# Joint attention pass: projection as a three-part product, dashes two groups ahead, a shorter ring, last biases added in the table phase

**Trace summary.** How to read it: one execution, slowest core, us unless ns; L and a number is a source line. 1 busy time by engine, 2 the same in 40 slices (tenths; PEclk the granted TensorE clock), 3 DMA queues, 4 the chain that set the end, 5 groups by cost and what they waited for, 6 DMA issues and landing times. The chain is left out here.

```text
span 3528.7 us, 62778 instructions
## 1 busy us (share of the span) xinstructions
PE 3074.5 (87%) x21762; PEld 2515.1 (71%) x21763; DVE 1911.5 (54%) x4456; ACT 1131.4 (32%) x2421; POOL 1537.3 (44%) x1512
## 2 busy tenths in 40 slices
PE   7985999999999699999799996799999996689930
PEld 6974777777777488899799996566666663489930
DVE  4854666666666454444422222566666664633357
ACT  2323444444344243333412212233333322323321
POOL 1335777777777200000000002777777771333346
PEclk9997999999999799999899997899999997589975
DMA  5746888888888464544565664888888874657777
GB/s 185 233 162 227 269 266 275 270 272 267 274 270 269 130 188 130 141 131 138 170 123 85 88 90 130 290 288 289 290 286 291 288 228 132 222 188 240 242 242 268
DMA packets 276408, 755.62 MB, mean 214 GB/s; under 512 B 86635, under 2 KB 99646, under 8 KB 272902
## 3 DMA queue, kind: packets, MB, share of 16 engines
q1 hardware_dynamic: 178886, 366.15, 35.3%
q0 software_dynamic: 97216, 385.59, 34.1%
HBM read 676.48 MB, written 167.42 MB: 239 GB/s over the span
## 5 line engine op out<-in xcount | busy, mean ns | idle before, releaser
L939 POOL DMA_INDIRECT k_rows<-tab,k_pick x576 | 583.9, 1014 | 227.6 <-issue 162.9
L2193 POOL DMA_INDIRECT m_rows<-tab,a_e x460 | 477.9, 1039 | 148.7 <-issue 137.5
L1394 PE MATMUL k_num<-k_rows,k_wt 128*32 128x384 f32 (+1 forms) x3200 | 283.1, 494 | 15.1 <-ACT k_wt L1034 15.1
L144 PE MATMUL g_prod<-g_w_hi,g_h_h 128*128 128x384 f32 x768 | 258.6, 337 | 10.1 <-DVE g_h_l L1804 10.1
L145 PE MATMUL g_prod<-g_w_lo,g_h_h 128*128 128x384 f32 x768 | 258.2, 336 | 0.0
L146 PE MATMUL g_prod<-g_w_hi,g_h_l 128*128 128x384 f32 x768 | 258.1, 336 | 0.0
L1656 PE MATMUL f_prod<-f_a_h,f_w_hi 128*128 128x512 f32 (+1 forms) x672 | 253.6, 377 | 2.2 <-DVE f_w_lo L1599 2.2
L1658 PE MATMUL f_prod<-f_a_h,f_w_lo 128*128 128x512 f32 (+1 forms) x672 | 246.4, 367 | 0.0
L1657 PE MATMUL f_prod<-f_a_l,f_w_hi 128*128 128x512 f32 (+1 forms) x672 | 246.3, 366 | 0.0
L1768 POOL MEMSET g_row<- 128x1 f32 x2 | 0.1, 100 | 542.3 <-issue 542.3
L2518 PE MATMUL m_pj<-a_w,m_at 128*128 128x384 f32 x600 | 208.4, 498 | 7.8 <-DVE m_x L2303 7.8
(11 more groups left out here) (377 smaller groups left out, 7648.8 us busy)
## 6 DMA issues: line engine op xcount, KB each, us to landing
agg<-k_outb SPq DMA_DIRECT2D x100, 384.0 KB
f_a_in<-agg SPq DMA_DIRECT2D x100, 384.0 KB, 7.4
g_h<-h SPq DMA_DIRECT2D x25, 1024.0 KB, 11.9
ys<-e_y SPq DMA_DIRECT2D x56, 384.0 KB, 3.3
h<-f_e SPq DMA_DIRECT2D x16, 1024.0 KB, 5.2
tab<-q_xn SPq DMA_DIRECT2D x25, 388.5 KB, 5.5
tab<-g_row SPq DMA_DIRECT2D x25, 385.5 KB, 4.6
m_own<-tab SPq DMA_DIRECT2D x25, 385.5 KB, 7.7
```

What stands on the lines that cost most here:

```text
L144: pe.matmul(out, x_hi[k], w_hi[k], start=(k == 0), stop=False)
L939: pool.indirect_dma_start(rows[:, place(u, n), :], None, dram["tab1"], at, bounds_check=bound, oob_is_err=False).then_inc(rows_in[i], 16)
L1394: mm = pe.matmul(num[i][o, 0:n], wt[u % 2][:, v, o], rows[:, place(u, 2 * (half + v) + g), a:a + n], start=(v == 0), stop=(v == 1), tile_p ...
L2193: pool.indirect_dma_start(rows[:, place(h, c) + k, :], None, tab, at, bounds_check=bound, oob_is_err=False).then_inc(rows_in[h % 2], 16)
```

**Starting point.**

- median of 3 runs: 3534.08 us (3533.99 to 3537.86)
- profiled execution: 3530.35 us, span 3528.7 us
- TensorE busy (whole span): 3074.5 us, 87%
- VectorE / ScalarE / GpSimd busy: 54% / 32% / 44%
- joint pass, 2440 to 2520 us: TensorE / VectorE / ScalarE / GpSimd busy: 75.45 / 53.89 / 26.19 / 63.46 of 80 us
- same stretch: granted TensorE clock, DMA busy share, rate: 1.00, 0.85, 286 GB/s
- 2280 to 2960 us: GpSimd's idle before a gather: 140.4 us, of it 129.2 issue, 11.2 behind edge sums

**Task.**

```python
# linear attention (xn is the normalised x)
q, k, v = heads(xn @ w_qkv.T)                         # 12 heads of 64
dash    = (64 ** -0.25) * q @ proj_mat.T              # 256 features per head
q_prime = exp(dash - diag - max(dash)) + 1e-4
mix     = ((q_prime @ context) / (q_prime @ k_sum)) @ w_proj.T + b_proj
# second graph attention layer, one head of 768
h2      = h1 @ W2
e       = leaky_relu(h2 @ a_src [src] + h2 @ a_dst [dst], 0.2)
gnn     = segment_sum(softmax_per_dst(e) * h2[src], dst) + b2
x       = x + gnn + mix
```

**Patch.** The attention and the projection weight are split into a part rounded to fp32r and the rest, and the projection is the sum of three fp32r products instead of one f32 product. The dashes, maxima and exponentials run two groups ahead instead of six, with one high part of the query and four heads of exponentials kept. All copies of turned features are on ScalarE. The ring has 32 places instead of 36; the last four lie in the space of the weight once that is split. Both last biases are added to the table's rows, instead of to x on GpSimd. The loads of a tile are issued in another order.

```diff
 # table phase, VectorE, behind the two logits of a tile
+                dve.wait_ge(dot_done, t * 2 + 2)
+                dve.tensor_tensor(row[b][:, 0:D], row[b][:, 0:D], last_b[:, :], ALU.add).then_inc(rowb_done, 1)
 # table phase, store
-                sp.wait_ge(dot_done, t * 2 + 2)
+                sp.wait_ge(rowb_done, t + 1)
 # joint pass
-    RING = 36
+    RING = 32
+        def later(t, g):
+            return divmod(6 * t + g + 2, 6)
 # GpSimd
+                        if h == 1 and place(h, c) == OWN:
+                            pool.wait_ge(wl_done, KC)
...
-                    gathers(0)
-                    pool.wait_ge(bias_in, 32)
-                    pool.tensor_tensor(bias[:, :], bias[:, :], att[1][:, :], ALU.add).then_inc(bias_done, 1)
...
-                for t in range(NT):
-                    pool.wait_ge(x_in[t % XR], 16 * (t // XR + 1))
-                    pool.tensor_tensor(x[t % XR][:, :], x[t % XR][:, :], bias[:, :], ALU.add).then_inc(xb_done, 1)
-                    if merged and t >= 1:
+                    for t in range(NT):
                         gathers(t)
 # ScalarE
-                for g in range(6):
+                for g in range(2):
                     exps(0, g)
                 for t in range(NT + 1):
                     for g in range(6):
-                        if t < NT and g % 2 == 0:
-                            spread_even(t, g)
-                        if t + 1 < NT:
-                            exps(t + 1, g)
-                        if g in (2, 3) and t >= 1:
-                            att_turned(t - 1, g - 2)
-                        if g == 4 and t + 2 < NT:
-                            qt_high(t + 2)
+                        if 1 <= t <= NT and g == 2:
+                            att_high(t - 1, 0)
+                        if t < NT:
+                            spread(t, g)
+                        td, gd = later(t, g)
+                        if td < NT:
+                            exps(td, gd)
+                        if 1 <= t <= NT and g == 2:
+                            att_high(t - 1, 1)
+                        if g == 2 and t + 1 < NT:
+                            qt_high(t + 1)
+                        if t == 0:
+                            weight_high(g)
 # VectorE: maxima(later(t, g)) for maxima(t + 1, g); spread_odd gone; and
+                def att_low(t, i):
...
+                    dve.tensor_tensor(at_l[:, 3 * i:3 * i + 3, :].rearrange("p k n -> p (k n)"), pj[:, 0:384], o.bitcast(F32),
+                                      ALU.subtract).then_inc(atl_done, 1)
...
+                        if g == 3 and t + 1 < NT:
+                            qt_low(t + 1)
+                        if t == 0:
+                            weight_low(g)
 # TensorE
-                    for k in range(KC):
-                        mm = pe.matmul(pj[:, 0:384], at[:, k, :], w[:, k, 384 * c:384 * c + 384], start=(k == 0), stop=(k == KC - 1))
-                    mm.then_inc(proj_full, 1)
+                    ks, o = range(KC), slice(384 * c, 384 * c + 384)
+                    product3(pe, pj[:, 0:384], [at_h[:, k, :] for k in ks], [at_l[:, k, :] for k in ks],
+                             [w_h[:, k, o] for k in ks], [w_l[:, k, o] for k in ks]).then_inc(proj_full, 1)
...
-                for g in (0, 2, 4):
-                    dashes(0, g)
+                dashes(0, 0)
...
+                        if 1 <= t <= NT and g == 2:
+                            att_turns(t - 1, 0)
...
-                        if t + 1 < NT and g % 2 == 0:
-                            dashes(t + 1, g)
+                        td, gd = later(t, g)
+                        if td < NT and g % 2 == 0:
+                            dashes(td, gd)
```

More of the change, by code:

```diff
@@ L1719, in phase_g @@
         a2 = s.sb("a2", [P, 2, D])
-        junk = s.sb("junk", [P, D])
+        junk, last_b = s.sb("junk", [P, D]), s.sb("last_b", [P, D])
         prod = [s.bank(f"prod{i}") for i in range(2)]
         a_in, in_sem, out_sem = s.sem("a_in"), s.sem2("in"), s.sem2("out")
-        ones_set, hi_done, lo_done, prod_full, row_done, dot_done = (s.sem(n) for n in (
-            "ones_set", "hi_done", "lo_done", "prod_full", "row_done", "dot_done"))
+        ones_set, hi_done, lo_done, prod_full, row_done, dot_done, bias_in, bias_done, rowb_done = (s.sem(n) for n in (
+            "ones_set", "hi_done", "lo_done", "prod_full", "row_done", "dot_done", "bias_in", "bias_done", "rowb_done"))
         SR = 16
@@ L1750, in load @@
                         sp.dma_start(a2[:, i, :], io[n].partition_broadcast(P)).then_inc(a_in, 16)
+                    sp.dma_start(last_b[:, :], io["b2"].partition_broadcast(P)).then_inc(bias_in, 16)
+                    sp.dma_start(junk[:, :], io["bproj"].partition_broadcast(P)).then_inc(bias_in, 16)
             def store(p, b, first, last):
@@ L1813, in _ @@
             dve.wait_ge(ones_set, 2)
+            dve.wait_ge(bias_in, 32)
+            dve.tensor_tensor(last_b[:, :], last_b[:, :], junk[:, :], ALU.add).then_inc(bias_done, 1)
+            dve.wait_ge(bias_done, 1)
             def step(p, b, first, last):
@@ L1865, in aggregate_general @@
         acc, outb = s.sb("acc", [HD, D + 1]), s.sb("outb", [HD, D])
-        res, bias = s.sb("res", [TW, D]), s.sb("bias", [TW, D])
+        res = s.sb("res", [TW, D])
         zt, mrow = s.bank("zt"), s.bank("mrow")
@@ L1900, in _ @@
                 sp.dma_start(pick[:, :], io["head_pick"]).then_inc(const_in, 16)
-                sp.dma_start(bias[:, :], io["b2"].partition_broadcast(TW)).then_inc(const_in, 16)
                 def before(T):
@@ L1948, in _ @@
             with dve.If(too_long(dve)):
-                dve.wait_ge(const_in, 48)
+                dve.wait_ge(const_in, 32)
                 dve.sem_inc(group_step, 1)
@@ L1965, in before @@
                     dve.tensor_copy(acc[:, :], own[:, 0:D + 1]).then_inc(state_step, 1)
[L1966 to L1969, removed]
+                    dve.sem_inc(state_step, 1)
                     dve.wait_ge(state_step, T * JS + JS)
@@ L2066, in mix_out @@
         pj_h, pj_l, ctx, diag, w, qt_l = held.pj_h, held.pj_l, held.ctx, held.diag, held.w, held.qt_l
-        qt_h = s.sb2("qt_h", [P, KC, P], F32R)
-        qp, qpt = s.sb("qp", [P, HEADS * M]), s.sb2("qpt", [P, 4 * P])
+        qt_h = s.sb("qt_h", [P, KC, P], F32R)
+        w_h, w_l = s.sb("w_h", [P, KC, D], F32R), s.sb("w_l", [P, KC, D], F32R)
+        lent = w[:, :, :].rearrange("p k n -> p (k n)")
+        qp, qpt = s.sb("qp", [P, 4 * M]), s.sb2("qpt", [P, 4 * P])
         mx, nb, rdn = s.sb("mx", [P, 2]), s.sb2("nb", [P, HEADS]), s.sb("rdn", [P, HEADS])
-        att, at = s.sb2("att", [P, D]), s.sb("at", [P, KC, P])
+        att, at_h, at_l = s.sb("att", [P, D]), s.sb("at_h", [P, KC, P], F32R), s.sb("at_l", [P, KC, P], F32R)
         x = [s.sb(f"x{i}", [P, D]) for i in range(XR)]
-        bias, eps = s.sb("bias", [P, D]), s.sb("eps", [P, 1])
+        eps = s.sb("eps", [P, 1])
         dash, turn = [s.bank(f"dash{i}") for i in range(2)], s.bank("turn")
         num, pj = s.bank("num"), s.bank("pj")
-        bias_in = s.sem("bias_in")
         ctx_in, diag_in, q_in, pj_in, w_in = held.ctx_in, held.diag_in, held.q_in, held.pj_in, held.w_in
@@ L2078, in mix_out @@
         x_in, stored = [s.sem(f"x_in{i}") for i in range(XR)], [s.sem(f"stored{i}") for i in range(XR)]
[L2079 to L2082, removed]
+        (eps_set, wh_done, wl_done, dash_full, mx_done, nb_done, exp_done, turn_full, qpt_done, num_full, rdn_done,
+         att_done, atr_full, ath_done, atl_done, proj_full, res_done) = (s.sem(n) for n in (
+             "eps_set", "wh_done", "wl_done", "dash_full", "mx_done", "nb_done", "exp_done", "turn_full", "qpt_done",
+             "num_full", "rdn_done", "att_done", "atr_full", "ath_done", "atl_done", "proj_full", "res_done"))
         if merged:
@@ L2085, in mix_out @@
             e, e_in = held.e, held.e_in
-            rows = s.sb("rows", [P, RING, TROW2])
+            OWN = RING - GR
+            rows = s.sb("rows", [P, OWN, TROW2])
+            extra = lent[:, 0:GR * TROW2].rearrange("p (r n) -> p r n", n=TROW2)
             ald, own = s.sb2("ald", [P, P]), s.sb2("own", [P, TROW2])
@@ L2109, in mine, with row, source_logits @@
             return longest <= CAP if merged else longest > CAP
+        def later(t, g):
+            return divmod(6 * t + g + 2, 6)
+        def row(r):
+            return rows[:, r, :] if r < OWN else extra[:, r - OWN, :]
+        def source_logits(r, n):
+            where = rows[:, r:r + n, D + 1:D + 2] if r < OWN else extra[:, :, D + 1:D + 2]
+            return where.rearrange("p (c k) a -> p c k a", k=GR)
         def place(h, c):
@@ L2150, in _ @@
                 load_x(0)
-                sp.dma_start(bias[:, :], io["bproj"].partition_broadcast(P)).then_inc(bias_in, 16)
-                if merged:
-                    sp.dma_start(att[1][:, :], io["b2"].partition_broadcast(P)).then_inc(bias_in, 16)
```

(128 more changed lines are left out.)

6 lines of the change are left out of this document (removed).

**After the run.** The kernel now needs 1.7% more time.

| | before | after |
|---|---|---|
| median | 3535.80 us (3533.99 to 3537.86, 4 runs) | 3595.81 us (3591.75 to 3598.53, 4 runs) |
| ratio to before, 95% interval | | 1.0169 (1.0151 to 1.0186) |
| span of the profiled execution | 3528.7 us | 3596.9 us |
| edge-maxima transpose, first to last tile | 700.1 us, 29.17 us per tile | 764.3 us, 31.85 us per tile |

The change made the kernel slower by 60 us. The time lies in the joint pass: 64 us from its first tile to its last. The table phase in front, where VectorE now adds the biases to each row, took 6 us more in this execution and 2 to 3 us more in five further runs with that addition. From the last tile's transpose to the first tile of the next phase took 4.6 us less. The phases that the change leaves alone took 7.5 us more ahead of the table phase and 6.0 us less behind the pass.

What follows compares the result with a forecast made beforehand. GpSimd's gathers and bias add, with TensorE close behind, were taken to fill the joint pass's period; 24 periods by 1.9 us save 46 us (3488 us), less some waits, net about 40 us: 3494 us, range 3477 to 3518.

Steps and rivals of the forecast that it cites:

- GpSimd and TensorE bound the joint pass before: Joint pass: GpSimd's gathers and bias add fill the 29.17 us period, TensorE is busy about 27.3 us; both get lighter.
- TensorE's saving: Projection in the joint pass: a half falls from 4.04 us to 3.1 us, two halves giving 1.85 to 1.95 us per tile.
- the shorter ring and the shorter lead of the dashes: Joint pass: waits for ring places and a few on the dashes' shorter lead cost about 0.4 us per tile together.
- the 2.6 us left: Joint pass, sums to logits: of 14.4 us, one slot's sum and eight gathers use 11.8 us, leaving 2.6 us for landing.
- the rest of the loop: Joint pass, from logits to the next sums: the prediction gave this leg no size of its own.
- the strongest way to the other side: Joint pass: rows land too late, the loop sets a 30 us period, giving 3555 us; chance of slower 0.05.
- the period would fall to 27.2 us if nothing else bound: Joint pass: period falls from 29.17 us to 27.2 us; 24 periods by 1.9 us are 46 us, or 3488 us.
- the split, the start and the table phase: Outside the joint pass's period: fewer groups ahead give back some microseconds, taken by the weight split and a table-phase addition.

**Why the prediction was wrong.**

The main cause of the slower kernel is the gather ring, cut from 36 to 32 places to make room for the split weights. With that cut alone the kernel before took 1.0161 times its time; the whole change took 1.0169; the change with its ring back at 36 took 0.9919.

- *That GpSimd and TensorE bound the joint pass before, and that both would get lighter.* Right, with one size off. A tile took 29.17 us, of which GpSimd's twenty gathers and its bias addition filled nearly all, and TensorE was busy for 27.5 us (75.45 of 80), not 27.3. With 36 places the changed kernel ran at 27.93 us per tile, with GpSimd's gathers one behind the other and TensorE at full clock. TensorE's saving was put at 1.85 to 1.95 us per tile. That sum took the length of one f32 projection half's record (4.04 us), which runs on beside the next instruction, less a three-part half's spacing (3.1 us). From first start to the next instruction's start the f32 half took 3.87 us and the three-part half 3.2 to 3.3 us, so two halves gave about 1.3 us.
- *That the shorter ring and the shorter lead of the dashes would take back about 0.4 us per tile.* This step failed. The prediction had the right loop in hand: a tile's 20 gathers fill five slots of four ring places, its last eight gathers (with 36 places, four) wait until the first slots of the tile before are summed, and the logits need their rows. It counted one slot's sum and eight gathers as 11.8 us of the 14.4 us between sums and logits in the trace before and took the 2.6 us left to be enough for the rows to land. The trace after has 2.35 us to the first gather, 10.1 us for eight, and 4.0 us for landing (4.9 and 4.5 us in the next two tiles): 16.5 us. The loop no longer fitted, so it set the period: 31.85 us instead of 27.2. The 4.0 us were in no row that was read: a gather's row ends when GpSimd is done with it. The Trainium skill, page "Perfetto Trace Analysis", section "DMA Instruction — SWDGE (GPSIMD)", says that such a record ends when the last transfer descriptor is written, not when the data has moved; the trace agrees, as the last of the eight ended at 2478.25 us and the logits were released at 2482.28 us.
- *That the rest of the loop would be no longer than before.* It was not counted at all. From the logits to the next sums the trace before has 14.7 us and the trace after 14.2 to 15.5 us in three tiles in a row, so the loop is 30.7 to 34.1 us there. Two projection halves stand in this leg, and what three-part products save (0.52 us per three at full clock, where one f32 product takes 0.65 us) is lost in part: in the first of these tiles TensorE came out of a 2.5 us wait for the maxima at half clock, with 0.95 us per three for about 3 us.
- *That the strongest way to the other side was this loop, at 30 us and 3555 us.* The mechanism was right, the time 41 us short, and its chance of 0.05 far too low: a margin of 2.6 us that has to hold a landing nobody had measured is no margin.
- *That the period would fall to 27.2 us if nothing else bound.* Nearly: 27.93 us was measured with 36 places, as the longer gathers add 1.9 us to the 26.0 us, not 1 us. The savings on the two engines do not both count in full: with one f32 product and 36 places a tile took 28.54 us, so the product's 1.3 us on TensorE came to 0.6 us of the period there. That run also kept four x tiles and the accumulator's own space, so the 0.6 us is not the product's alone.
- *That the split, the start and the table phase come out even.* About: the table phase was 2 to 6 us longer and the end of the pass 4.6 us shorter, against 64 us in the pass. The forecast's own sum is off by a little too: 46 us less 0.4 us on each of 24 tiles is 36 us, where it said about 40.

The two-group lead is cleared as a cause of the loss: the changed kernel with 36 places keeps it and is faster than before. To make room for the 36 places it had two x tiles instead of four, loaded later, and a moved accumulator. Why the changed kernel with these and 32 places is 0.7% slower than the change is open. So is whether another leg of the loop can be cut: with one projection half moved ahead of the transpose of the maxima the time did not fall (ratio 1.0201).

**What to carry to other kernels.**

A ring that feeds a stage with a closed loop (place free, load, land, use, place free) has a depth below which the loop and not the busiest engine sets the period; before shortening it to pay for a faster stage, add the loop up around its whole circle, with the landing time read from the consumer's release and not from the end of the issuing instruction. Here four places fewer put 5.2 us of gathers into the loop; the 1.3 us saved on TensorE could not show. When the waits along such a circle rise while its engines grow less busy, suspect the loop; the test is to change the depth alone, in both directions.

**What the runs showed of the hardware.**

Three-part products of rounded operands cost 0.52 us per three at 384 columns, where one f32 product, two records, cost 0.65 us (3.87 us for six); in the joint pass six three-part products took 3.2 to 3.3 us. In the changed kernel a wait of 2.54 us on TensorE was followed by matmuls at the lower clock (0.317 us apart instead of 0.173 us), and the granted clock in 80 us stretches of the pass was 0.91 to 0.94; with 36 places the waits were 1.1 to 1.3 us and the clock 1.00. In the kernel before with its ring cut to 32, one wait of 2.31 us was followed by full clock and one of 2.10 us by a granted clock of 0.54 over 3 us, so here the length of the wait alone did not tell. Most of GpSimd's gathers kept their 1.30 us apart at 302 GB/s and a DMA share of 0.89, a tile's twenty taking 27.9 us. Gathered rows released the logits 4.0 to 4.9 us after the end of the last gather's record, in three tiles of the changed kernel.
